# Live keys of a graph stage: two MAX8 rounds over 16 parts and one over the whole row, and 264 sorted candidates

## The chip, the cores and the metric

The kernel runs on one core of a Trainium2 chip. The metric is the device time of one launch in microseconds; the time of a kernel is the median of its runs.

## The reference

The kernel computes one tower: 64 images of 96 x 96 are turned by two levels of a Haar wavelet into 8 x 8 tokens, a class token is put in front (65 tokens of 64 features per image, 4160 nodes in all), four state-space layers with layer norms follow, and then a graph stage: attention over 262144 edges gives every node gates for four small expert networks, of which the best two count.

```python
h = _L0_tok_ref(x, W, b)                                    # 64 x 64 tokens
h = jnp.concatenate([cls_tok broadcast, h], axis=1)         # 64 x 65 x 64 -> 4160 nodes
h = h + _L0_attn_ref(_layernorm(h), ...)                    # four layers
h = h + _L0_ffn_ref(_layernorm(h), ..., edge_index)         # edges, gates, experts
```

`edge_index` is drawn from 0 to 16383, while there are only 4160 nodes. An edge whose target is beyond the nodes does nothing. One whose source is beyond them reads the last node, and is counted by another part of the kernel (`keep_last`). The edges with a target below 4160 and a source below 4159 are the live ones; these the kernel has to find, to order by target and to gather.

## The kernel before, in words

The edges lie as 128 rows (partitions) of 2048. VectorE makes one number of each edge, its key, that orders by target and then by source (`keys_dve`); an edge that is not live gets a key far below `LIVE`. Then it picks the live keys of each row, in three steps that the change touches:

- `take_round`, three times (`TAKE // 8` at line 2022): the row is cut into 16 parts of 128 keys; MAX8 takes the eight largest of each part (line 1069), and MATCH_REPLACE8 overwrites these in the part (line 1073). So 24 of each part, 384 candidates in a row, stand behind the 2048 keys in the tile `key`.
- `bounds_dve`: line 1089 takes the largest of the 16 twenty-fourth values of a row. If that is live in some row, a part may hold more live keys than were taken. The result, and the count of live keys, go through two transposes on TensorE (`bounds_pe`, lines 743 and 744), and VectorE makes flags and block counts of them (`ctl`), among them `more`, and `nbig`, the longest row in blocks of 32.
- `extract_dve`: with the flag at zero it sorts the candidates alone, four MAX8 and four MATCH_REPLACE8 to a block of 32 (lines 1126 and 1128); with the flag at one `order_dve` sorts over the whole tile, keys and candidates.

`classes_dve` then splits the sorted keys into target and source, waits for the tokens (line 1158, `tok_mm` 4, because its rows lie where the images were), and writes ten blocks of one-hot class rows (line 1168). TensorE adds these up block by block in `edges_pe` (lines 754 and 766), and `starts_dve` reads the counts from line 1173 on.

The order on the other engines is the program's own. TensorE: image rows (1947), `bounds_pe`, image columns (1953), tokens (1961), weight preparation (817 to 841), `edges_pe`, then the layers. ScalarE copies each product of the image maps out of the accumulators (1817, 1822). GpSimd spreads the token weights, marks the sources (`mark_sources`, line 1062, which VectorE waits for ahead of line 1093), and goes on when line 766 is done (line 921); later it gathers the node rows of the edges (line 915).

Of the kernel before, what the change touches and what calls it, by code (L numbers as in the profile page):

```python
# [19 lines left out]
ALU = mybir.AluOpType  # L20
ACT = mybir.ActivationFunctionType
X = mybir.AxisListType.X

P = 128
# [9 lines left out]
ECOL = EDGES // P  # L34
# [6 lines left out]
UPPER = 16  # L41
FIXED = 6
PARTS = 16
TAKE = 24
KEY0 = NODES // 2
DEAD = -4.0e9
LIVE = -1.0e8
# [68 lines left out]
def tower(nc, x, cls_tok, tok_W, tok_b, Win, bin_, Wout, bout, A, Bm, Cm, Dm, W_gat, att_src, att_dst,  # L116
          b_gat, ln_gamma, ln_beta, W1, b1, W2, b2, edge_index, c_step, c_eye, c_before, c_pick, c_wave,
          c_waver, out):
    with ExitStack() as ctx:
        def sb(name, shape, dt=F32):  # L120
            return ctx.enter_context(nc.sbuf_tensor(name, shape, dt))
# [86 lines left out]
        etmp = late[:, 3 * ECOL:4 * ECOL]  # L208
        gath = late[:, 0:CW * NF].rearrange("p (l f) -> p l f", f=NF)
        scans = gath  # L210
        key = sb("key", [P, ECOL + PARTS * TAKE])
        tabs = sb("tabs", [P, 2 * ECOL])
        cls_tab = tabs[:, 0:ECOL]
        lkey_tab = tabs[:, ECOL:]
# [72 lines left out]
        ecnt = sb("ecnt", [P, 8])  # L287
# [743 lines left out]
        def keys_dve(v):  # L1031


            keys = key[:, 0:ECOL]
            v.wait_ge(e_in[0], 16)
            v.wait_ge(e_in[1], 16)
            v.tensor_scalar(keys, raw[:, 1, :], float(NODES), float(NODES), ALU.min, ALU.mult)
            v.tensor_scalar(etmp, raw[:, 0, :], float(NODES - 1), DEAD, ALU.is_ge, ALU.mult)
            v.drain()
            v.scalar_tensor_tensor(srcf, raw[:, 0, :], float(NODES - 1), etmp, ALU.min, ALU.add)  # L1040
            v.drain()
            v.scalar_tensor_tensor(keys, keys, float(-KEY0 * NODES), srcf, ALU.add, ALU.add)
            v.drain()
            v.tensor_scalar(etmp, keys, float(KEY0 * NODES), DEAD, ALU.is_ge, ALU.mult)
            v.drain()
            v.tensor_tensor(keys, keys, etmp, ALU.add)
            v.memset(lkey_tab, 4 * DEAD)
            v.drain().then_inc(keys_ok, 1)
            v.tensor_scalar(srcf, keys, LIVE, 0.0, ALU.is_ge, ALU.add, accum_out=ecnt[:, 0:1])
# [15 lines left out]
        def take_round(v, k):  # L1065

            n = ECOL // PARTS
            for q in range(PARTS):
                v.max(key[:, ECOL + q * TAKE + 8 * k:ECOL + q * TAKE + 8 * k + 8], key[:, q * n:(q + 1) * n])  # L1069
            v.drain()  # L1070
            for q in range(PARTS):
                part, at = key[:, q * n:(q + 1) * n], ECOL + q * TAKE + 8 * k
                v.match_replace(part, key[:, at:at + 8], part, 4 * DEAD)  # L1073
            v.drain()

        def score_weights(v):

            v.wait_ge(w_in, 16 * (len(weight_dmas) + 1))
            tmp = junk[:, 0:4 * HE].rearrange("p (k q f) -> p k q f", k=2, q=2)
            for k in range(2):  # L1080
                v.tensor_tensor(tmp[:, k], wg2[:, :, HF], mid(att[:, k, :], 2), ALU.mult)
            v.drain()
            for k, part in enumerate((AS, AD)):
                v.reduce_sum(wg2[:, :, part], tmp[:, k].rearrange("p q (a b) -> p q a b", a=HEADS), axis=X)
            v.drain()

        def bounds_dve(v):

            v.tensor_reduce(ecnt[:, 6:7], key[:, ECOL + TAKE - 1:ECOL + PARTS * TAKE:TAKE], axis=X, op=ALU.max)
            v.drain().then_inc(ctl_mm, 1)  # L1090
            score_weights(v)
            v.wait_ge(far_ok, 1)
            v.scalar_tensor_tensor(lastkey[:, :], raw[:, 1, :], -1.0, code_a, ALU.mult, ALU.add)
            v.wait_ge(ctl_mm, 2)
            v.reduce_max(junk[0:1, 0:1], bank6[0:1, 0:P], axis=X)
            v.reduce_max(junk[0:1, 1:2], bank6[0:1, P:2 * P], axis=X)
            v.drain()
            v.tensor_scalar(ctl[0:1, 3:4], junk[0:1, 1:2], LIVE, None, ALU.is_ge)
            to_blocks(v, ctl[0:1, 0:1], junk[0:1, 0:1], BLK - 1, 4, 2)
            to_blocks(v, ctl[0:1, 2:3], junk[0:1, 0:1], BIG - 1, 5, 1)  # L1100
            to_blocks(v, ctl[0:1, 5:6], junk[0:1, 0:1], WIDE - 1, 8, 1)
            v.drain().then_inc(nblk_ok, 1)

        def order_dve(v, nbig, keys, start=0):

            with v.Fori(start, nbig) as i:
                for q in range(BIG // 8):
                    v.max(top[:, 8 * q:8 * q + 8], keys)
                    v.drain()
                    v.match_replace(keys, top[:, 8 * q:8 * q + 8], keys, 4 * DEAD)  # L1110
                    v.drain()
                v.tensor_copy(lkey_tab[:, bass.ds(i * BIG, BIG)], top[:, :])
                v.drain()

        def extract_dve(v, nbig):
            more = nc.vector.value_load(ctl[0:1, 3:4], min_val=0, max_val=1)
            with v.If(more == 1):
                order_dve(v, nbig, key[:, :])
            with v.Else():

                keys = key[:, ECOL:]
                for b in range(FIXED):
                    with v.If(nbig > b):
                        for q in range(BIG // 8):
                            best = lkey_tab[:, b * BIG + 8 * q:b * BIG + 8 * q + 8]
                            v.max(best, keys)
                            v.drain()
                            v.match_replace(keys, best, keys, 4 * DEAD)
                            v.drain()
                with v.If(nbig > FIXED):  # L1130
                    order_dve(v, nbig, keys, FIXED)
            v.drain()
# [129 lines left out]
        def to_blocks(v, out_i, in_f, less_one, shift, least):  # L1262

            v.tensor_scalar(out_i, in_f, float(less_one), None, ALU.add)
            v.drain()
            v.tensor_scalar(out_i, out_i, shift, None, ALU.logical_shift_right)
            if least:
                v.drain()
                v.tensor_scalar(out_i, out_i, float(least), None, ALU.max)
# [750 lines left out]
        def _(v):  # L2020
            keys_dve(v)
            for k in range(TAKE // 8):
                take_round(v, k)
            bounds_dve(v)
            nbig = nc.vector.value_load(ctl[0:1, 2:3], min_val=1, max_val=ECOL // BIG)
            extract_dve(v, nbig)
            nwide = nc.vector.value_load(ctl[0:1, 5:6], min_val=1, max_val=ECOL // WIDE)
            classes_dve(v, nwide, nbig)
# [144 lines left out]
```

## Time and profile before

| | us |
|---|---|
| median of 3 runs | 591.41 (591.25 to 593.65) |
| the profiled execution | 589.42 |
| its span | 587.5 |
| VectorE busy | 487.9 (83%) |
| GpSimd busy | 359.1 (61%) |
| TensorE busy | 336.8 (57%) |
| ScalarE busy | 244.9 (42%) |

The span goes from the first to the last instruction; the execution's time has what lies around it as well. Busy shares are means over stages that differ much. VectorE is the busiest, but has no single stage that sets the time: a reader follows the chain that ended last, in order of time, through the stage in question, and then looks at what each engine there waits for.

### The profile page before, as it was taken

How to read it: one execution, taken by the hardware profiler on the slowest of the kernel's cores; microseconds unless marked ns; L12 is line 12 of the kernel's file. 1: busy time of each engine (PE TensorE's matmuls, PEld its weight loads, DVE VectorE, ACT ScalarE, POOL GpSimd, SP SyncE). 2: the span in 40 equal slices, each digit the busy share in tenths (PEclk: the TensorE clock that was granted, in tenths of full speed). 3: DMA queues.
4: the chain of work that ended last, by engine and by line, in shares of the span. 5: the costliest groups of instructions: out<-in, count | busy, mean ns of one | idle time of the engine just before them, and what ended most of it. 6: DMA issues, size and time to landing. Idle time of an engine off the chain costs nothing.

```text
span 587.5 us, 7988 instructions
## 1 busy us (share of the span) xinstructions
PE 336.8 (57%) x2188; PEld 261.3 (44%) x2188; DVE 487.9 (83%) x1578; ACT 244.9 (42%) x604; POOL 359.1 (61%) x551
## 2 busy tenths in 40 slices
PE   0586998846747585608789999988687300000000
PEld 0581347845647585608655655757466300000000
DVE  3997879789999989997778999999995689434886
ACT  0122011042777767657622325977894200000332
POOL 3080000399999999950037777777776778777720
PEclk9999555857959596958855555766696555555555
DMA  9600000030000000001143322222121494112111
GB/s 258 128 12 1 0 1 2 3 143 2 0 2 1 1 2 1 2 1 34 42 138 51 47 42 42 31 31 36 20 39 21 78 271 114 8 10 63 11 42 36
DMA packets 39146, 25.93 MB, mean 44 GB/s; under 512 B 33130, under 2 KB 37179, under 8 KB 37815
## 3 DMA queue, kind: packets, MB, share of 16 engines
q1 hardware_dynamic: 31047, 22.68, 14.5%
q0 software_dynamic: 6304, 2.43, 5.1%
q10 hardware_dynamic: 1744, 0.25, 0.3%
q8 instruction: 18, 0.29, 0.2%
q14 instruction: 33, 0.27, 0.2%
HBM read 13.99 MB, written 11.35 MB: 43 GB/s over the span
## 4 chain that ended last, share of the span: by engine, by line
POOL 33%; DVE 27%; PE 15%; issue 13%; DVEq 4%; ACT 4%; DMA 2%; POOLq 1%; ACTq 0%; SPq 0%
POOL late L915 28%; DVE oh L1224 6%; POOL key L998 5%; PE wide L1961 4%; DVE xc L890 3%; DVE s L887 2%; DVE key L1073 2%; DVE u L900 2%; PE bank L754 2%; DVE s L894 2%; DVE key L1069 2%; PE wide L737 1%; DMA late<-in_edge_index 1%; PE wide L721 1%; ACT sq L712 1%
## 5 line engine op out<-in xcount | busy, mean ns | idle before, releaser
L915 POOL DMA_INDIRECT late<-node_tab,srci x164 | 166.0, 1012 | 95.4 <-issue 95.4
L649 PEld LDWEIGHTS wide<-w,oh 128*128 128x128 f32 x264 | 51.7, 291 | 46.7 <-issue 33.8
L938 POOL TENSOR_SCALAR spread_room<-spread_room,key 128x128 f16<-128x128 f16 x160 | 70.1, 460 | 1.6 <-issue 1.6
L935 POOL TENSOR_SCALAR late<-spread_room,key 128x128 f16<-128x128 f16 x160 | 69.9, 459 | 2.0 <-issue 2.0
L555 ACT ACTIVATE spread_room<-wlin,iota 128x160 bf16<-128x160 bf16 x198 | 64.6, 420 | 0.0
L721 PE MATMUL wide<-eye,u 128*128 128x128 f32 x112 | 23.7, 395 | 66.2 <-DVE u L900 60.6
L649 PE MATMUL wide<-w,oh 128*128 128x64 f32 x264 | 57.9, 389 | 6.4 <-ACT oh L688 6.4
L640 PE MATMUL wide<-uT,w 64*128 64x512 f32 (+1 forms) x72 | 57.6, 924 | 0.0
L721 PEld LDWEIGHTS wide<-eye,u 128*128 128x128 f32 x112 | 21.0, 212 | 68.3 <-DVE u L900 55.9
L1224 DVE SCALAR_TENSOR_TENSOR oh<-iota,late,bank 128x128 f16<-128x128 f32 x160 | 43.7, 334 | 0.0
L921 POOL TENSOR_SCALAR key<-tabs 128x160 f32<-128x160 f32 x1 | 0.3, 324 | 68.2 <-PE bank L766 68.2
L688 ACT ACTIVATE oh<-wide,b1c 128x512 f32<-128x512 f32 (+1 forms) x36 | 23.2, 647 | 40.8 <-PE wide L640 40.8
L1579 DVE COPY_PREDICATED late<-tabs,bank 128x768 f32<-128x768 uint16 x33 | 33.7, 1021 | 2.5
L1947 PE MATMUL wide<-waver,spread_room 96*96 96x32 f32 x128 | 20.7, 348 | 21.4 <-DMA pick<-c_pick 21.4
L515 DVE TENSOR_SCALAR spread_room<-bank 128x192 bf16<-128x192 bf16 x192 | 31.8, 241 | 0.2
L1947 PEld LDWEIGHTS wide<-waver,spread_room 96*96 96x96 f32 x128 | 20.6, 280 | 21.4 <-DMA pick<-c_pick 21.4
L614 ACT ACTIVATE key<-halves,key 128x193 f16<-128x193 f16 x80 | 28.6, 443 | 0.6 <-PE bank L792 0.6
L614 ACT ACTIVATE spread_room<-halves,key 128x193 f16<-128x193 f16 x80 | 28.2, 450 | 0.0
L677 ACT ACTIVATE late<-late 128x512 f32<-128x512 f32 (+1 forms) x2 | 1.0, 522 | 62.8 <-DVEq L1599 62.8
L1961 PE MATMUL wide<-spread_room 32*128 32x512 f32 x32 | 26.1, 1007 | 1.1 <-ACT spread_room L1822 1.1
L737 PE MATMUL wide<-wlin,uT 128*128 128x128 f32 x192 | 26.3, 287 | 0.0
L658 ACT ACTIVATE uT<-wide 128x512 f32<-128x512 f32 x28 | 16.7, 597 | 21.3 <-PE wide L721 21.1
(356 smaller groups left out, 914.2 us busy)
## 6 DMA issues: line engine op xcount, KB each, us to landing
spread_room<-ye_tab SPq DMA_DIRECT2D x4, 1056.0 KB, 11.3
ye_tab<-oh SPq DMA_DIRECT2D x64, 64.0 KB
late<-node_tab,srci POOLq DMA_INDIRECT x164, 4.0
spread_room<-in_x SPq DMA_DIRECT2D x4, 576.0 KB, 10.5
late<-in_edge_index SPq DMA_DIRECT2D x2, 1024.0 KB, 6.5
tab_save<-tabs SPq DMA_DIRECT2D x1, 2048.0 KB, 6.3
scan_tab<-late SPq DMA_DIRECT2D x1, 1536.0 KB, 6.0
h<-h_tab SPq DMA_DIRECT2D x1, 1056.0 KB, 8.0
```

The lines of the kernel that those rows point to most:

```text
L555: m = act.activation(hl[:, d], codes, ACT.Sign, bias=iota[:, d:d + 1], scale=-1.0)
L614: m = act.activation(rank_steps[g % 2][:, j, 0:CW + 1], halves[:, :], ACT.Sign, bias=rloc[:, c:c + 1], scale=-1.0)
L640: pe.matmul(wide[:, (k % 2) * 512:(k % 2) * 512 + n], w1[lo:lo + 64, e, :], rhs, start=True, stop=True).then_inc(hid_mm, 1)
L649: last = pe.matmul(wide[:, (2 + b) * 512 + H * r4:(2 + b) * 512 + H * r4 + H], hidT[:, b, P * r4:P * r4 + P], w2[:, e, :], start=True, sto ...
L721: last = (pe.transpose(wide[:, 128 * i:128 * i + 128], u[:, 2 * i:2 * i + 2, :], eye[:, :]) if i < 16 else pe.transpose(wide[0:64, 2048:20 ...
L915: pool.indirect_dma_start(gath[:, l, :], None, node_tab, bass.IndirectOffsetOnAxis(ap=srci[:, l:l + 1], axis=0)).then_inc(signal, 16)
L935: pool.tensor_scalar(lo_rows_[:, j, :], hi_rows[:, j, :], klo[:, c + j:c + j + 1], 0.0, ALU.mult, ALU.add)
L938: pool.tensor_scalar(hi_rows[:, j, :], hi_rows[:, j, :], khi[:, c + j:c + j + 1], 0.0, ALU.mult, ALU.add)
L1224: v.scalar_tensor_tensor(unused[:, j, :], iota[:, 0:P], cls[:, j:j + 1], base[:, :] if offsets is None else offsets, ALU.is_equal, ALU.mul ...
L1579: v.copy_predicated(adst[:, :, :], mid(place_m[:, s, :].bitcast(U16), HEADS), bc(node_dst[:, s, :], CW))
L1947: last = pe.matmul(wide[0:SIDE, (i % 4) * 512 + 32 * k:(i % 4) * 512 + 32 * k + 32], xs[:, 4 * i + k, :], waver[:, :], start=True, stop=True)
L1961: last = pe.matmul(wide[:, i * 512:i * 512 + 512], lhs, tokwd[:, g, :, :], start=(g == 0), stop=(g == 3))
```

## The change

`TAKE` becomes 16, so `take_round` runs twice and leaves 256 candidates. `bounds_dve` then takes one MAX8 over all 2048 keys of the row, as they stand after the replacements, and puts its eight values behind the candidates: 264 in a row (`PICKED`). The flag is made from the last of these eight, by a copy in place of the reduction. `extract_dve` sorts over 264 candidates; in the branch for too many live keys the eight values are first overwritten in the row. The tile `key` keeps its size (2048 + 3 x 128).

```diff
--- before.py
+++ after.py
@@ -41,7 +41,8 @@
 UPPER = 16
 FIXED = 6
 PARTS = 16
-TAKE = 24
+TAKE = 16
+PICKED = PARTS * TAKE + 8
 KEY0 = NODES // 2
 DEAD = -4.0e9
 LIVE = -1.0e8
@@ -208,7 +209,7 @@
         etmp = late[:, 3 * ECOL:4 * ECOL]
         gath = late[:, 0:CW * NF].rearrange("p (l f) -> p l f", f=NF)
         scans = gath
-        key = sb("key", [P, ECOL + PARTS * TAKE])
+        key = sb("key", [P, ECOL + 3 * P])
         tabs = sb("tabs", [P, 2 * ECOL])
         cls_tab = tabs[:, 0:ECOL]
         lkey_tab = tabs[:, ECOL:]
@@ -1086,7 +1087,9 @@
 
         def bounds_dve(v):
 
-            v.tensor_reduce(ecnt[:, 6:7], key[:, ECOL + TAKE - 1:ECOL + PARTS * TAKE:TAKE], axis=X, op=ALU.max)
+            v.max(key[:, ECOL + PARTS * TAKE:ECOL + PICKED], key[:, 0:ECOL])
+            v.drain()
+            v.tensor_copy(ecnt[:, 6:7], key[:, ECOL + PICKED - 1:ECOL + PICKED])
             v.drain().then_inc(ctl_mm, 1)
             score_weights(v)
             v.wait_ge(far_ok, 1)
@@ -1115,10 +1118,12 @@
         def extract_dve(v, nbig):
             more = nc.vector.value_load(ctl[0:1, 3:4], min_val=0, max_val=1)
             with v.If(more == 1):
-                order_dve(v, nbig, key[:, :])
+                v.match_replace(key[:, 0:ECOL], key[:, ECOL + PARTS * TAKE:ECOL + PICKED], key[:, 0:ECOL], 4 * DEAD)
+                v.drain()
+                order_dve(v, nbig, key[:, 0:ECOL + PICKED])
             with v.Else():
 
-                keys = key[:, ECOL:]
+                keys = key[:, ECOL:ECOL + PICKED]
                 for b in range(FIXED):
                     with v.If(nbig > b):
                         for q in range(BIG // 8):
```

## Rows read from the trace of the kernel before

**Rows 1.** The page's chain of work that ended last, shares of the span by engine.

```profile
POOL 33%; DVE 27%; PE 15%; issue 13%; DVEq 4%; ACT 4%; DMA 2%; POOLq 1%; ACTq 0%; SPq 0%
```

**Rows 2.** The chain in order of time, 0 to 150: start us, us, what.

```profile
39.68 1.07 DVE key L1069 x5
...
47.21 0.07 issue
47.28 0.19 DVE ecnt L1089
...
48.14 6.48 PE wide L1953 x8
...
55.71 26.06 PE wide L1961 x32
...
100.99 11.04 PE bank L754 x160
```

**Rows 3.** Timeline 47 to 60: start us, us, instruction [idle before <-releaser].

```profile
47.55 0.37 PE L743 MATMUL bank<-eye,ecnt 128*1 128x128 f32 x1 [5.44 <-DVEq L1090]
...
48.31 2.29 DVE L1093 SCALAR_TENSOR_TENSOR lastkey<-late,xc 128x2048 f32<-128x2048 int32 x1
```

**Rows 4.** Timeline 0 to 60: TensorE, ScalarE and GpSimd beside the selection.

```profile
21.42 20.69 PE L1947 MATMUL wide<-waver,spread_room 96*96 96x32 f32 x128 [21.42 <-DMA pick<-c_pick]
...
35.44 7.11 POOL L1062 TENSOR_SCALAR xc<-late 128x2048 f32<-128x2048 int32 x1 [0.26 <-issue]
...
42.15 0.27 ACT L1817 ACTIVATE spread_room<-wide 96x128 f32<-96x128 f32 x1 [1.01 <-PE wide L1947]
```

**Rows 5.** VectorE's groups, 20 to 112: busy us, mean ns | idle before.

```profile
L1126 DVE MAX8 tabs<-key 128x8 f32<-128x384 f32 x20 | 11.2, 561 | 3.6 <-issue 2.2
L1128 DVE MATCH_REPLACE8 key<-tabs,key 128x384 f32<-128x384 f32 x20 | 10.9, 543 | 0.0
```

**Rows 6.** Single lines: duration ns min/median/max, MAX8 of 2048, one-column copy.

```profile
L1454 DVE MAX8 conv<-lastkey x2: 2295/2295/2295, 350.3 to 355.1; 128x8 f32<-128x2048 f32 x2
...
L1211 DVE COPY ecnt<-ecnt x1: 132/132/132, 120.3 to 120.3; 128x1 f32<-128x1 f32 x1
```

**Rows 7.** VectorE's timeline, 54 to 113.

```profile
54.89 0.56 DVE L1126 MAX8 tabs<-key 128x8 f32<-128x384 f32 x1 [1.86 <-issue]
...
81.16 0.54 DVE L1128 MATCH_REPLACE8 key<-tabs,key 128x384 f32<-128x384 f32 x1
83.11 0.29 DVE L1141 TENSOR_SCALAR late<-tabs 128x256 f32 x1 [1.41 <-issue]
...
87.23 22.11 DVE L1168 TENSOR_TENSOR spread_room<-tabs,iota_h 128x2048 f16<-128x2048 f32 x10 [0.26 <-issue]
112.13 0.29 DVE L1173 COPY late<-bank 128x128 f32<-128x128 f32 x1 [2.78 <-PE bank L766]
```

**Rows 8.** Stretches of 3 us: busy of each engine, granted clock, DMA share, GB/s.

```profile
48.00:51.00 3.00, 3.00 (x5) 0.71 (x5) 2.92 (x5) 0.98 (x1) 0.00 (x0) 1.00 0.00 0
...
57.00:60.00 3.00, 3.00 (x5) 1.18 (x4) 2.71 (x7) 0.00 (x0) 0.00 (x0) 0.56 0.00 0
...
102.00:105.00 3.00, 3.00 (x31) 3.00 (x30) 3.00 (x3) 0.00 (x0) 0.00 (x0) 0.50 0.00 0
...
108.00:111.00 3.00, 3.00 (x58) 3.00 (x56) 1.34 (x1) 0.00 (x0) 0.00 (x0) 1.00 0.00 0
```

**Rows 9.** TensorE's weight loads in time, 20 to 84.

```profile
56.68 0.18 PEld L1961 LDWEIGHTS wide<-spread_room 32*128 32x128 f32 x1 [0.24 <-issue]
57.11 0.18 PEld L1961 LDWEIGHTS wide<-spread_room 32*128 32x128 f32 x1 [0.24 <-issue]
57.68 0.33 PEld L1961 LDWEIGHTS wide<-spread_room 32*128 32x128 f32 x1 [0.39 <-issue]
58.53 0.33 PEld L1961 LDWEIGHTS wide<-spread_room 32*128 32x128 f32 x1 [0.52 <-issue]
```

**Rows 10.** The chain in order of time, 255 to 345.

```profile
301.51 1.17 POOL late L915
```

## The prediction

> **What bounds the kernel now.** I read the page's chain first: no engine sets the whole time, it passes from VectorE to TensorE, back to VectorE for the layers and ends on GpSimd [rows 1]. So the stretch of the change has to be read by itself, in time order. There the chain runs through the three rounds of `take_round` on VectorE, the reduction at line 1089, the two small transposes of `bounds_pe` (743, 744), then line 1953, line 1961, the weight preparation and the class counts at line 754, which end with the marker matmul of line 766 at 100.99 + 11.04 = 112.03 [rows 2]. The reader is to see the hand-over at 47.55: TensorE stood idle for 5.4 us and what ended this was the drain behind line 1089 [rows 3]. `bounds_pe` stands in TensorE's program ahead of the column maps, so everything behind it, though it does not need the bounds, waits for the third round. The second view is VectorE's own timeline: its candidate sort (54.89 to 81.70), classes and class rows (87.23 to 109.34) run beside TensorE, and at the end VectorE waits 2.78 us for line 766 [rows 7]. So the sort is covered; the selection is not.
>
> **The change part by part, on the path to the bounds.** From the first MAX8 of the third round to the start of line 1089 it is 47.28 - 39.68 = 7.60 us [rows 2]. This round goes. So does line 1089's reduction, 0.19 us; its drain and the signal, 0.08 us to 47.55, stay as they are. In its place stand one MAX8 over 2048 keys, a drain and a copy of one column. The same MAX8 shape exists at line 1454: 2.295 us; a one-column copy takes 0.132 us [rows 6]; a drain between two dependent instructions costs about 0.07 us (47.21 to 47.28 [rows 2]). The new hand-over is 39.68 + 2.295 + 0.07 + 0.132 + 0.08 = 42.26 in place of 47.55: 5.29 us earlier.
>
> Can TensorE use all of it? Its image maps (line 1947) end at 21.42 + 20.69 = 42.11, and ScalarE's last copy of them starts at 42.15 and takes 0.27, to 42.42 [rows 4]. From the hand-over to line 1953 it is 48.14 - 47.55 = 0.59 us [rows 2, 3], so that line would come at 42.26 + 0.59 = 42.85, behind both. So 5.29 us arrive, with little more to be had: had the selection cost nothing, TensorE would still be busy until 42.11, so no more than 5.44 us could come of it. What is late next is then both at once, line 1947 and the bounds. On GpSimd the marks that VectorE waits for before line 1093 end at 35.44 + 7.11 = 42.55 [rows 4]; VectorE comes to that wait 0.76 us after the hand-over at the latest (line 1093 starts at 48.31 [rows 3], the hand-over is at 47.55), now at 43.02. It still finds them ready.
>
> **In the sort.** 20 MAX8 and 20 MATCH_REPLACE8 run over 384 candidates, 0.561 and 0.543 us each [rows 5]. From 384 to 2048 elements a MAX8 grows from 0.561 to 2.295 us [rows 5, 6], that is 1.04 ns an element, so 264 candidates save 120 x 1.04 = 0.125 us on each MAX8, and, taking the same slope for the replacement, as much there: 20 x 0.25 = 5.0 us on VectorE. I cost this at nothing in the sum. The work that hides it is line 1961 and the preparation behind it on TensorE. Worked out: the sort starts 5.29 us earlier, at 49.60, and ends after 26.81 - 5.0 = 21.8 us at 71.4; classes start 1.41 us later and the class rows after another 4.1 us, at 76.9; line 1158 lets them go when line 1961 is done, at 81.77 - 5.29 = 76.48. They end at 99.0. TensorE begins to count at 100.99 - 5.29 = 95.70, and takes the ten blocks one after another in 11.04 us [rows 2], so it wants the last block at about 105.6. VectorE is then 6.6 us ahead, where it was 110.9 - 109.34 = 1.6 us before. If the sort saved nothing, the 1.6 us would remain and the sum would be the same. Its worth shows only if TensorE gets faster there.
>
> **Code and the branch.** The added MATCH_REPLACE8 stands in the branch for too many live keys, which does not run here (rival four). The program loses 48 instructions of the third round on VectorE and gains four or so. Before the sort VectorE stands 1.86 us, before the classes 1.41 us, with no wait that the profile shows [rows 7]; these are the branches and register loads. I bound what the new layout does to them by -1.9 and +1.9 us, and take nothing: both lie beside TensorE's work, with 6.6 us of room.
>
> **TensorE's clock.** This is the unknown of size. In lines 1953 and 1961 each pass of 512 columns starts 0.85 us after the other (57.68, 58.53), but four of line 1961's took 0.43 us (56.68 to 57.11), with weight loads of 0.18 in place of 0.33 us [rows 9]. The granted clock was 0.56 in 57 to 60, that is it fell there from 2.4 to 1.2 GHz, while the engine was busy for all 3.00 us; it still stood at 0.50 in 102 to 105, in the class counts, and was back at 1.00 in 108 to 111 [rows 8]. The 1.00 in the row of 48 to 51 does not fit line 1953's pace, eight passes in 6.48 us [rows 2], which is that of the half clock; there I go by durations. The change shifts this stretch by 5.29 us and closes TensorE's gap before it. From the rows: if the four fast passes are lost, 4 x 0.425 = 1.7 us are lost; if there are as many again, 1.7 us are won. For the counts, 31 matmuls in 3.00 us at half and 58 at the full clock give 160 matmuls in 15.5 or 8.3 us against 11.04: +4.5 to -2.7 us. Nothing in the rows favours one side; I take zero, and the ends for the range.
>
> By the Trainium skill, "TensorE: Matmul & The Clock Gate", Part 1: The HAM clock gate, the half clock is the resting state, work lifts it and idleness brings it back, so closing a gap of 5.4 us should keep the engine fast. The trace here speaks against that reading for this stretch, since the clock fell in the middle of uninterrupted work [rows 8]. By that rule the time would be that of rival two.
>
> **The sum.** Behind 112.03 every piece of work that I followed hangs on line 766, VectorE's layers at once and GpSimd's scaling too; the chain later goes into the gathers of line 915, which begin at 301.51 [rows 10]. I found no load or other input with a date of its own after 43 us. So 5.29 us go through to the end: the profiled execution, with a span of 587.5 and 589.42 in all, would be 582.2 and 584.1. It was 2.0 us quicker than the median of 591.41, so I apply the difference to the median: 591.41 - 5.3 = **586.1 us**.
>
> **Rivals.** One, the shift arrives but the clock's pattern falls worse: the four fast passes gone (+1.7) and the counts lifted a little later (+1.2, a quarter of the bound): 589.0. For it: the clock changes in two places of this stretch. Against it: it can as well fall better, and the executions of one kernel vary by as much anyhow (591.25 to 593.65, and 589.42).
> Two, the closed gap keeps TensorE at 2.4 GHz. Line 1961 has 28 slow passes, so 28 x 0.425 = 11.9 us more; then VectorE is the bound: class rows ready at 99.0, sixteen matmuls of 11.04 / 160 = 0.07 us behind them, line 766 at 100.3, 11.7 us earlier: 579.7. For it, only that the gap goes; against it, the fall during work, and line 1947, 20.69 us of work without a gap, which did not lift it for line 1953.
> Three, the gap closes but something else holds TensorE, so that nothing comes: 591.4. Against it: the wait is shown as VectorE's drain alone, and the other two inputs are there at 42.42.
> Four, slower: some row keeps eight or more live keys beyond sixteen in each of its parts; then the new eighth value is live, the flag is one and `extract_dve` sorts whole rows. Its place is line 1118; each of the 20 rounds goes over 2312 elements, 2.295 + 264 x 0.00104 = 2.57 us twice and 0.24 us of loads and drains, 20 x 5.4 = 108 us in place of 21.8. That is 86 us on VectorE, some 80 of them past TensorE's work (6.6 us of room): 666. It decides from one row on. Counted in the input, a part holds 8.25 live keys on average; 9 of the 2048 parts hold more than sixteen, and the fullest row has three left over; the longest row has 158, in keeping with the 20 rounds seen [rows 5]. So the flag should stay zero.
>
> **How the numbers follow.** Forecast 0.76, one 0.12, two 0.04, three 0.05, four 0.03. The time given is the forecast's. 0.5% of 591.41 is 2.96 us, about what a measurement of this kernel can tell from no change; faster by more means below 588.45. That is the forecast but for an upper edge of 0.03, two, and a quarter of one: 0.73 + 0.04 + 0.03 = 0.80. The edge, the rest of one, and three make 0.17 for the same; four is the 0.03 of slower. The range takes in 586.1 with the clock's 1.7 us and the executions' spread on both sides, and reaches to rival one: 582.8 to 589.2.
>
> **What would show it.** Right: two groups of sixteen MAX8 and one MAX8 of 2048 at about 39.7; the wait of line 743 for VectorE near nothing; lines 1953 and 1961 some 5.3 us earlier; the sort's MAX8 at about 0.436 us; VectorE's wait for line 766 up from 2.78 to about 7.8 us; the gathers starting at about 296.2. Wrong: a MAX8 of over 2.4 us at that place, a pace of line 1961 other than 0.85 us, an idle TensorE after 42.3, whole-row instructions in the sort, or a gathers' start that did not move.

## The result and the profile after

The changed kernel takes 589.83 us (median of 20 runs, 584.98 to 591.28); the kernel before, in 20 runs beside it, 592.98 us (590.41 to 594.73). The ratio is 0.9938, 95% interval 0.9919 to 0.9956: 3.7 us faster (2.6 to 4.8), where 5.3 us was forecast, a ratio of 0.9911. The direction was right; 589.83 lies just outside the range of 582.8 to 589.2. The profiled execution of after has a span of 585.3 and 587.16 us in all; before had 587.5 and 589.42. So the profiled pair shows only 2.2 us. The page's chain of after, shares of the span by engine, against [rows 1]:

```profile
POOL 34%; DVE 28%; issue 13%; PE 13%; DVEq 4%; ACT 4%; DMA 2%; POOLq 1%; ACTq 0%; SPq 0%
```

TensorE's share of the path is two points smaller, and no engine has taken it over alone; as before, the stretch has to be read by itself. First the hand-over from VectorE to TensorE. The chain of waits of after, in order of time from 0 to 150 (start us, us, what; the first lines answer [rows 2]):

```profile
8.86 1.23 DVE key L1038
...
39.33 2.29 DVE key L1090
41.70 0.15 DVE ecnt L1092
41.94 0.37 PE bank L744
42.31 0.21 PE bank L745
42.52 3.57 PE wide L1958 x4
46.11 2.82 ACT spread_room L1827 x3
48.98 23.80 PE wide L1966 x32
...
92.00 11.58 PE bank L755 x160
```

The third round has gone. One MAX8 over 2048 keys starts at 39.33, and `bounds_pe` starts at 41.94, 2.61 us behind it; the prediction had 2.58. The whole lies 0.35 us earlier than the rest explains, because the edge load landed earlier in this execution: the first operation on its data (line 1038) starts at 8.86, before at 9.21. Counted from that operation, the hand-over comes after 41.94 - 8.86 = 33.08 us, and before after 47.55 - 9.21 = 38.34: **5.26 us earlier, 5.29 were predicted**. TensorE's side, from the timeline of 38 to 50 (start us, us, engine, line, instruction, idle before and its releaser; it answers [rows 3]):

```profile
41.94 0.37 PE L744 MATMUL bank<-eye,ecnt 128*1 128x128 f32 x1 [0.27 <-DVEq L1093]
...
42.96 2.29 DVE L1096 SCALAR_TENSOR_TENSOR lastkey<-late,xc 128x2048 f32<-128x2048 int32 x1
```

The wait of 5.44 us is now 0.27, and line 1096 (1093 before) finds its marks without a wait. The sort, in VectorE's groups of 20 to 112 (busy us, mean ns, idle before; it answers [rows 5]):

```profile
L1131 DVE MAX8 tabs<-key 128x8 f32<-128x264 f32 x20 | 8.7, 436 | 3.9 <-issue 2.6
L1133 DVE MATCH_REPLACE8 key<-tabs,key 128x264 f32<-128x264 f32 x20 | 8.4, 418 | 0.0
```

436 ns is the predicted 0.436 us, and the replacement saves the same 0.125 us: 5.0 us of VectorE, as worked out. VectorE's timeline of 48 to 107 (it answers [rows 7]):

```profile
49.20 0.44 DVE L1131 MAX8 tabs<-key 128x8 f32<-128x264 f32 x1 [1.85 <-issue]
...
73.21 0.29 DVE L1146 TENSOR_SCALAR late<-tabs 128x256 f32 x1 [1.82 <-issue]
...
77.32 22.11 DVE L1173 TENSOR_TENSOR spread_room<-tabs,iota_h 128x2048 f16<-128x2048 f32 x10 [0.25 <-issue]
103.67 0.29 DVE L1178 COPY late<-bank 128x128 f32<-128x128 f32 x1 [4.24 <-PE bank L767]
```

VectorE's halts before the sort and the classes are 1.85 and 1.82 us (1.86 and 1.41 before). VectorE waits 4.24 us for the counts in place of 2.78; they are read at 103.67 where it was 112.13, 8.46 us earlier. That is 3.2 us more than the hand-over's 5.26: 0.35 us from the load; the rest, 2.85, is TensorE's faster work in this execution, for which the next rows show the clock. The windows of after (us, then busy us and instructions of TensorE, weight loads, VectorE, ScalarE, GpSimd; granted clock; DMA) answer [rows 8]:

```profile
48.00:51.00 3.00, 2.02 (x5) 1.03 (x6) 1.30 (x4) 0.93 (x2) 0.00 (x0) 1.00 0.00 0
51.00:54.00 3.00, 3.00 (x7) 1.26 (x6) 2.46 (x10) 0.00 (x0) 0.00 (x0) 0.82 0.01 3
54.00:57.00 3.00, 3.00 (x5) 1.14 (x4) 2.63 (x9) 0.00 (x0) 0.00 (x0) 0.50 0.00 0
...
90.00:93.00 3.00, 3.00 (x30) 2.88 (x29) 3.00 (x3) 0.73 (x3) 0.00 (x0) 0.50 0.00 0
```

The clock still falls from 2.4 to 1.2 GHz in the midst of work, only some passes later: line 1966 takes 23.80 us for its 32 passes, against 26.06 for line 1961 of before. From the first column map to the end of that line it is 48.98 + 23.80 - 42.52 = 30.26 us, where before had 33.63 [rows 2]. But of 8.46 us only 2.2 are left in the span. Where the rest went can be read from a table of stages of the two profiles, in us: start of the column maps; VectorE's read of the counts; the last copy into the node table; the first and the last gather; the end of the span.

| kernel | columns | counts read | node copy | first gather | last gather | span |
|---|---|---|---|---|---|---|
| before | 48.1 | 112.1 | 295.6 | 301.5 | 561.6 | 587.5 |
| after | 42.5 | 103.7 | 288.0 | 294.7 | 559.0 | 585.3 |
| difference | -5.6 | -8.4 | -7.6 | -6.8 | -2.6 | -2.2 |

The gathers start at 294.7, earlier than the predicted 296.2 [rows 10]; the end does not. The layers gave back 0.8 us, the store of the node table another 0.8, the gather stream on GpSimd 4.2, the end 0.4. Two of these have rows of their own.

**The store.** The chain of after, 286 to 296:

```profile
287.98 0.66 DVE sq L2088
...
290.21 3.06 DMA node_tab<-sq
...
294.69 1.17 POOL late L916
```

and of before, 294 to 303:

```profile
295.61 0.66 DVE sq L2083
...
297.84 2.23 DMA node_tab<-sq
...
```

The same last piece of the node table takes 3.06 us to land in place of 2.23, and GpSimd's gathers wait for it. What moved in these microseconds, by queue (packets, MB, share of 16 engines), for after, 288.5 to 295:

```profile
q1 hardware_dynamic: 289, 0.55, 35.6%
q14 instruction: 1, 0.01, 0.3%
```

and for before, 296 to 302:

```profile
q1 hardware_dynamic: 318, 0.65, 41.1%
```

In after one packet of instructions is among the store's packets. The profile's name for this queue says that it is a piece of the program being loaded (33 such packets carry 0.27 MB in the whole span, so 8 KB each).

**The gather stream.** From the first gather to the last GpSimd is the path; a gather takes 0.94 us and 0.30 us to the next. The timeline of after, 373 to 379.5:

```profile
373.65 4.02 DVE L1526 TENSOR_SCALAR tabs<-tabs 128x192 bf16<-128x192 bf16 x33
373.93 3.86 POOL L916 DMA_INDIRECT late<-node_tab,srci  x1 [0.30 <-issue]
...
378.09 0.94 POOL L916 DMA_INDIRECT late<-node_tab,srci  x1 [0.30 <-issue]
```

One gather lasts 3.86 us, through the whole run of 33 comparisons on VectorE. In before's timeline (378 to 384) gathers of the usual length lie beside the same comparisons:

```profile
381.69 2.52 DVE L1521 TENSOR_SCALAR tabs<-tabs 128x192 bf16<-128x192 bf16 x19
381.94 0.94 POOL L915 DMA_INDIRECT late<-node_tab,srci  x1 [0.30 <-issue]
383.19 0.94 POOL L915 DMA_INDIRECT late<-node_tab,srci  x1 [0.30 <-issue]
```

The gather of 3.86 us makes 2.9 of the 4.2 us. Another 0.8 us is a gather beside the two-input sum of line 1589, which takes 1.24 us beside the same sum in before (line 1584). The timeline of after, GpSimd, 464 to 471:

```profile
467.54 2.04 POOL L916 DMA_INDIRECT late<-node_tab,srci  x1 [0.31 <-issue]
```

So three questions went to the chip: does the shift of 5.26 us carry to the end; is the packet of instructions the change's doing; is the slow gather?

### The profile page after: what moved, and what is told of

Read it like the earlier page. It is cut to its first block, busy times and chain, and to the rows that moved or that the text cites. A ratio compares the mean times of both kernels' runs of the same rounds, so it can differ in the third digit from the quotient of the medians.

```text
span 585.3 us, 7940 instructions
## 1 busy us (share of the span) xinstructions
PE 331.1 (57%) x2188; PEld 258.8 (44%) x2188; DVE 476.7 (81%) x1531; ACT 244.7 (42%) x604; POOL 366.0 (63%) x551
## 4 chain that ended last, share of the span: by engine, by line
POOL 34%; DVE 28%; issue 13%; PE 13%; DVEq 4%; ACT 4%; DMA 2%; POOLq 1%; ACTq 0%; SPq 0%
POOL late L916 29%; DVE oh L1229 7%; POOL key L999 5%; PE wide L1966 4%; DVE xc L891 3%; DVE s L888 2%; DVE u L901 2%; PE bank L755 2%; DVE s L895 2%; DVE key L1074 1%; ACT sq L713 1%; DMA late<-in_edge_index 1%; PE wide L722 1%; DVE key L1070 1%; DVE u L2068 1%
## 5 line engine op out<-in xcount | busy, mean ns | idle before, releaser
L916 POOL DMA_INDIRECT late<-node_tab,srci x164 | 170.0, 1037 | 94.5 <-issue 94.5
L936 POOL TENSOR_SCALAR late<-spread_room,key 128x128 f16<-128x128 f16 x160 | 72.3, 478 | 2.0 <-issue 2.0
L722 PE MATMUL wide<-eye,u 128*128 128x128 f32 x112 | 25.3, 419 | 69.8 <-DVE u L901 64.4
L722 PEld LDWEIGHTS wide<-eye,u 128*128 128x128 f32 x112 | 22.7, 224 | 71.3 <-DVE u L901 58.6
L1966 PE MATMUL wide<-spread_room 32*128 32x512 f32 x32 | 23.8, 929 | 1.1 <-ACT spread_room L1827 1.1
```

The lines of the kernel that those rows point to most:

```text
L722: last = (pe.transpose(wide[:, 128 * i:128 * i + 128], u[:, 2 * i:2 * i + 2, :], eye[:, :]) if i < 16 else pe.transpose(wide[0:64, 2048:20 ...
L916: pool.indirect_dma_start(gath[:, l, :], None, node_tab, bass.IndirectOffsetOnAxis(ap=srci[:, l:l + 1], axis=0)).then_inc(signal, 16)
L936: pool.tensor_scalar(lo_rows_[:, j, :], hi_rows[:, j, :], klo[:, c + j:c + j + 1], 0.0, ALU.mult, ALU.add)
L1966: last = pe.matmul(wide[:, i * 512:i * 512 + 512], lhs, tokwd[:, g, :, :], start=(g == 0), stop=(g == 3))
```

## The experiments

Every ratio below is against runs of the kernel before on the same chip (medians 590.67 to 591.25). None of these kernels leaves work out.

### The slow gather: b_even and a_even

The comparison of line 1521 (1526 in after) is made a form that also adds up its row into a column that nobody reads; each takes longer, and there is no run of short ones.

```diff
-                v.tensor_scalar(place_m[:, s, :], place_b[:, :], float(s), None, ALU.is_equal)
+                v.tensor_scalar(place_m[:, s, :], place_b[:, :], float(s), 0.0, ALU.is_equal, ALU.add, accum_out=junk[:, s:s + 1])
```

> The kernel before, with the 33 fast bf16 comparisons of chunk_places (the second loop over s) written in the slower form that also sums, like the first loop, whose rows stand beside undisturbed gathers. Theory F: the earlier hand-over goes through to the end in full, and what blurs it is one gather of GpSimd's stream that takes about 3 us longer (3.86 in place of 0.95 us in the profile of after) when it falls into those 33 comparisons, in some executions and not in others. Then the slow gather is gone from the trace, the spread of the executions shrinks by up to 3 us, and the median falls by 0 to 3 us. Rival R: the stream is even on average, and part of the shift is absorbed regularly further on; then median and spread are those of before.

> The changed kernel with the same slower comparisons. Theory F: 5.3 us (4.5 to 6) below b_even, ratio to before about 0.987, no gather of over 3 us in the stream except the one at the start of the expert sums. Rival R: about 3.2 us below b_even, as the changed kernel is below before.

Measured: b_even 589.64 us, ratio 0.9971 (0.9951 to 0.9990), with runs of 587.99 to 591.29, where the kernel before spread from 588.31 to 594.88. a_even 586.34 us, ratio 0.9900 (0.9856 to 0.9943). Neither profile has a slow gather beside the comparisons (gather streams of 260.0 and 259.6 us, against 264.3 in after); b_even has one of 1.73 us at 473.68, beside the sum of line 1584. By the ratios a_even lies 4.2 us below b_even, by the medians 3.3, and this difference is known to some 2.9 us each way: the pair does not tell the expected 5.3 us from the rival's 3.2. Nor is a narrower spread shown, since a_even's six runs go from 582.19 to 588.33. What does bear on the question are the kept profiles that have the fast comparisons. A gather of 1.56 to 3.86 us lies beside them in two of the four without the change (b_fold and b_order2, below) and in four of the seven with it (after, a_same, a_fold and a_late). So it is a loss of 0.6 to 2.9 us that some executions have and others don't, after's profile has it, and no run ties it to the change.

### Does the shift carry: a_late, a_wide, a_same, a_slack

a_late puts two unread MAX8 over 2048 keys ahead of the bounds copy. This hands over some 4.4 us later, and keeps all else of the change.

```diff
+            v.max(key[:, ECOL + PICKED:ECOL + PICKED + 8], key[:, 0:ECOL])
+            v.max(key[:, ECOL + PICKED + 8:ECOL + PICKED + 16], key[:, 0:ECOL])
```

> The changed kernel with two more MAX8 over 2048 keys ahead of the bounds, which nobody reads: the hand-over to TensorE comes 2 x 2.29 = 4.6 us later, all else alike. Theory F: 4.6 us above the changed kernel, ratio to before 1.000 to 1.003. Rival R: 2.5 to 3 us above the changed kernel, ratio about 0.998, since as much of a shift is lost on the way as was lost of the 5.3 us.

Measured: 591.05 us, ratio 0.9998 (0.9972 to 1.0024). From the edge load's first operation (9.36) to the hand-over (46.84) it is 37.48 us: 0.86 earlier than before, 4.40 later than after. The chain of a_late, 0 to 150:

```profile
9.36 1.23 DVE key L1038
...
46.84 0.37 PE bank L744
```

The gain is gone, with the sort's 264 candidates still in place.

a_slack has the same two instructions right behind the hand-over, where VectorE alone bears them.

> The changed kernel with two unread MAX8 over 2048 keys behind the hand-over, ahead of the weights of the scores: VectorE's sort, classes and class rows come 4.6 us later, TensorE's hand-over stays. By the room of 6.6 us worked out ahead, no change against a_same (within 1 us), the class rows end about 2 us before TensorE wants the last block. If the shorter sort carries part of the gain, or if VectorE's earlier start costs something, a_slack differs from a_same by 2 to 4.6 us up or down.

Measured: 586.40 us, ratio 0.9921 (0.9896 to 0.9946). The same 4.6 us of VectorE work cost the whole gain in front of the hand-over and nothing that can be told behind it.

a_wide is after with the sort over the 384 candidates of before.

```diff
+            v.memset(key[:, ECOL + PICKED:], 4 * DEAD)
...
-                keys = key[:, ECOL:ECOL + PICKED]
+                keys = key[:, ECOL:ECOL + 3 * P]
```

> The changed kernel with the sort over 384 candidates as before, the last 120 filled with dead keys. Both theories: VectorE sorts 5.0 us longer beside TensorE's tokens, and the time stays that of the changed kernel, ratio to before 0.992 to 0.996, VectorE's wait for the class counts back to about 3 us. If the shorter sort carries a part of the gain, the time is up to 5 us above the changed kernel.

Measured: 584.90 us, ratio 0.9900 (0.9865 to 0.9934). The sort's group is that of before again:

```profile
L1132 DVE MAX8 tabs<-key 128x8 f32<-128x384 f32 x20 | 11.2, 561 | 3.6 <-issue 2.3
```

a_same is after itself, timed beside a_slack.

> The changed kernel itself, on the chip of the other three, since a_wide with the longer sort came out at a ratio of 0.990 elsewhere and the changed kernel at 0.9938. Theory F (the shift of 5.3 us goes through in full, blurred by the executions): 0.988 to 0.9935. Rival R (part of it is absorbed regularly): 0.993 to 0.996.

Measured: 586.37 us, ratio 0.9915 (0.9888 to 0.9943). What follows from the four: the hand-over carries the gain, about one to one, and the shorter sort is worth nothing that can be measured; a_wide and a_same, timed on different chips, differ by 0.9 us, known to some 2.6 us each way.

### The packet of instructions: a_pad2 and b_pad2

The change takes some 45 instructions out of VectorE's program ahead of the node table's store. If this moved a load of instructions into that store, as many harmless instructions would move it out again (F2 in the expectations). a_pad2 is after with 45 one-column fills at the start of VectorE's program, where VectorE waits for the edge load anyway; b_pad2 is before with 83.

```diff
+            for c in range(83, 128):
+                v.memset(junk[:, c:c + 1], 0.0)
```

By the Trainium skill, "Vector Engine (DVE) Microarchitecture Reference", section 1.2, an instruction is exactly 64 bytes. By an estimate from that figure a packet of 8 KB is 128 instructions, so 83 more stand as 45 fewer (128 - 45 = 83).

> The changed kernel with 45 one-column fills of an unused tile at the start of VectorE's program, where it waits for the edges for 9 us, so that its later instructions stand again where they stood before the change (three instructions more in the branch, 48 fewer in front of it). In all six profiles of the changed kind 6.6 to 6.8 us pass from the last copy of the node rows to the first gather, in all three of the kind before 5.9; in the changed kind one 8 KB fetch of instructions lies among the packets of the node table's store. Theory F2: this fetch is VectorE's and its place follows from the length of the program; then the stretch is 5.9 us again, and the time 0.8 us below a_same (ratio about 0.990). Rival: the 0.8 us come from something else; the stretch stays at 6.7.

> The kernel before with 83 such fills, so that its VectorE instructions stand 128 minus 45 places further, which for fetches of 128 instructions is where they stand in the changed kernel. Theory F2: 6.7 us from the copy of the node rows to the first gather in place of 5.9, ratio 1.000 to 1.002. Rival: 5.9 us as before.

Measured: a_pad2 584.94 us, ratio 0.9897 (0.9868 to 0.9927); b_pad2 592.87 us, ratio 1.0033 (1.0014 to 1.0053). The rows are sharper than the times. The chain of a_pad2, 286 to 300:

```profile
291.60 2.24 DMA node_tab<-sq
```

and of b_pad2, 286 to 303:

```profile
296.76 3.04 DMA node_tab<-sq
```

with the queues of b_pad2 from 295 to 301.5:

```profile
q1 hardware_dynamic: 293, 0.57, 34.2%
q14 instruction: 1, 0.01, 0.3%
```

The 45 fills take the packet out of the store, and the store is back at 2.24 us; 83 fills put it into the store of the kernel before, where it was not. From the node copy to the first gather it is 5.9 us in the profiles of before, b_even, b_fold, b_order2 and a_pad2, and 6.6 to 6.8 in those of after, a_same, a_even, a_wide, a_slack, a_fold, a_late and b_pad2. The last piece of the store lands after 2.23 to 2.25 us in the first group and 3.01 to 3.06 in the second. That 83 fills do what 45 missing instructions did agrees with the 128; no third number was tried. Near the end VectorE halts in after, in the chain of 555 to 587,

```profile
571.03 0.43 issue
```

in a_same (0.43 us) and in b_pad2 (0.42 us, at 573.06), but neither in before nor in a_pad2. Together this is about 0.8 + 0.3 = 1.1 us of the path that the program's length decides. b_pad2 is slower by 2.0 us (0.8 to 3.1), which holds that sum, but lies above the expected 1.000 to 1.002 and does not price it. For in b_pad2 a packet of instructions also lies in the edge load (queues of 0 to 11):

```profile
q14 instruction: 1, 0.01, 0.2%
```

No other profile has an 8 KB packet there, and the load takes 8.99 us in b_pad2, where before has 7.96 and no other profile more than 8.12. So up to 1.0 us of its 2.0 may come from the start of the program; how much is not shown, since it is one execution.

### Is it the wait at all: b_order2

The kernel before, with `bounds_pe(pe)` moved behind the column maps in TensorE's program.

```diff
-            bounds_pe(pe)
             ...
+            bounds_pe(pe)
```

> The kernel before, with the two transposes of the bounds moved behind the column maps in TensorE's program: the hand-over no longer stops TensorE, the selection stays at three rounds. TensorE's 5.4 us of idleness go and line 1953 starts at about 42.5. By the sum of the prediction VectorE then gets its bounds at about 49.1 in place of 47.6, sorts until 83.2, writes class rows until 110.9, and TensorE, ready to count at 95.3, waits for it: line 766 at 112.0, so no gain, ratio 0.997 to 1.003. If the room between the engines is wider than I worked out: up to 5 us faster. If the closed gap keeps TensorE at the full clock, the token products (line 1961) take about 14 us in place of 24 to 26.

Measured: 589.45 us, ratio 0.9970 (0.9949 to 0.9991). The timeline of 40 to 75:

```profile
42.20 5.50 PE L1952 MATMUL wide<-spread_room,wave 96*32 96x512 f32 x8 [0.36 <-ACT spread_room L1817]
47.63 0.27 PE L743 MATMUL bank<-eye,ecnt 128*1 128x128 f32 x1
...
48.85 23.75 PE L1961 MATMUL wide<-spread_room 32*128 32x512 f32 x32 [0.84 <-ACT spread_room L1822]
```

TensorE's gap is closed and its columns come at 42.2, as in after. But the counts are read at 111.2, where before had 112.1: the chain of waits now runs on VectorE all through this stretch, with its third round, the long sort and the class rows. So 0.9 us is won there (the time says 1.8, 0.5 to 3.0): with before's work on VectorE, the closed gap alone brings little. With no gap in front, line 1961 still takes 23.75 us.

### A version that beats both: b_fold, a_fold, a_best2

A stretch of eight slow gathers stands in every profile. The timeline of before, GpSimd, 480 to 510:

```profile
485.79 0.95 POOL L915 DMA_INDIRECT late<-node_tab,srci  x1 [0.30 <-issue]
487.05 3.06 POOL L915 DMA_INDIRECT late<-node_tab,srci  x1 [0.31 <-issue]
490.41 1.96 POOL L915 DMA_INDIRECT late<-node_tab,srci  x1 [0.30 <-issue]
```

They lie beside the eight sums of `fold_experts`; two of VectorE's groups of before, 480 to 512:

```profile
L1328 DVE TENSOR_TENSOR spread_room<-spread_room,b2r 128x2112 f32<-128x2112 f32 x4 | 9.2, 2351 | 0.2 <-issue 0.2
L1331 DVE TENSOR_TENSOR spread_room<-spread_room 128x2112 f32<-128x2112 f32 x3 | 6.9, 2353 | 0.1
```

b_fold (before) and a_fold (after) cut each of the eight sums into four pieces; the first stands for all:

```diff
+            parts = [slice(0, 8), slice(8, 16), slice(16, 24), slice(24, SLOTS)]
...
-                v.tensor_tensor(ye[:, e], ye[:, e], mid(b2r[:, e, :], SLOTS), ALU.add)
+                for a in parts:
+                    v.tensor_tensor(ye[:, e, a], ye[:, e, a], mid(b2r[:, e, :], a.stop - a.start), ALU.add)
```

> The kernel before, with the eight sums of fold_experts over 2112 elements (2.3 us each) cut into four pieces each (0.7 us). In both traces the eight gathers that run beside them take 2 to 3 us in place of 0.95. Theory F, in which GpSimd's gather stream is the path from its first gather to its last and everything that slows one gather is paid in full: gathers there at 1.0 to 1.3 us, the last gather 7 to 9 us earlier, ratio to before 0.985 to 0.988. Rival: the stream isn't the path there (VectorE's sums are, or the transfers), or the gathers wait as long for 32 short sums as for 8 long ones: ratio 0.998 to 1.003.

> The changed kernel with the same cut sums. Theory F: 5.3 us (4 to 6.5) below b_fold, ratio to before about 0.977. Rival R: about 3.2 us below b_fold. If the stream isn't the path there: as a_same.

Measured: b_fold 582.59 us, ratio 0.9863 (0.9833 to 0.9893); a_fold 578.38 us, ratio 0.9783 (0.9756 to 0.9810). The difference of the two ratios is 0.0080, 4.7 us, known to some 2.4 us each way: the change is worth about as much on this base. A piece in a_fold, from VectorE's groups of 460 to 500, and a gather that starts beside the pieces:

```profile
L1335 DVE TENSOR_TENSOR spread_room<-spread_room,b2r 128x512 f32<-128x512 f32 (+1 forms) x16 | 10.1, 707 | 0.2 <-issue 0.2
```

```profile
489.89 1.40 POOL L916 DMA_INDIRECT late<-node_tab,srci  x1 [0.30 <-issue]
491.60 0.94 POOL L916 DMA_INDIRECT late<-node_tab,srci  x1 [0.30 <-issue]
```

a_best2 is a_fold with the slower comparisons and the 45 fills.

> The changed kernel with the cut sums, the slower comparisons and the 45 fills together. Theory F: the gains add, since each takes a delay off the same stream: about 8 us of the cut sums, 1 us on average of the comparisons, 0.8 us of the fetch, so 1 to 3 us below a_fold, ratio to before 0.973 to 0.977, with no gather of over 2 us in the stream and a narrower spread of the executions.

Measured: 578.63 us, ratio 0.9789 (0.9758 to 0.9820): no gain over a_fold, where 0.973 to 0.977 was expected, though the store is back at 2.25 us and there is no slow gather beside the comparisons. The span of its profile is 3.7 us shorter than a_fold's (575.9 against 579.6), but the medians don't follow. In this profile the part behind the last gather takes 27.6 us where it is 26.4 in a_fold; its last gather lands after

```profile
548.33 3.71 DMA key<-scan_tab,endi
```

against 2.4 us in before and after. In these microseconds 140 packets of SP's queue are moving, and in after's last landing one; the only issue of that queue there is the store of the result, 535.5 KB. That a stream which ends early runs into this store is one reading; it rests on one execution, and why the medians are equal is left open.

## Why the prediction was right and wrong

**The hand-over, right.** 5.26 us against 5.29, and the same 33.08 us from the edge load's first operation in after, a_same and a_pad2. The cap also held: line 1952 and the bounds are now late together. Line 744 waits 0.27 us.

**The sort at nothing, right.** It became shorter by the predicted 5.0 us, and a_wide, which takes this back, is as fast (0.9900 against 0.9915 for a_same, intervals overlap). Its cover, VectorE's wait for the counts, was thinner than forecast in after's profile, 4.24 us in place of 7.8, because line 1966 ran faster there; in a_same it is 6.59 us and in a_pad2 7.44. b_order2 shows the other side: when TensorE runs ahead and VectorE keeps its old work, VectorE sets the time.

**The shift goes through to the end, right in kind.** a_late against a_same and a_wide shows 4.4 us of hand-over worth 4.9 to 5.8 us by the ratios, and 3.6 us against the first measurement of after, with intervals of 1.9 to 2.6 us each way. No load with a date of its own held it up.

**Code and the branch, wrong: the step of the mechanism that failed.** The prediction took the new layout of the program at nothing, since both halts that it looked at lie beside TensorE's work. Those halts did that: 1.85 and 1.82 us, covered. But the 45 missing instructions moved every later load of VectorE's program too, and one of them landed in the store of the node table, which has no cover: 0.8 us, and 0.3 us more in a halt near the end. The bound of 1.9 us was wide enough; it was laid beside the wrong stretch. 5.26 - 1.1 = 4.2 us would give a ratio of 0.9929, inside the interval of each time that after was measured. In a_pad2, where the packet is out of the way, the ratio is 0.9897 (0.9868 to 0.9927), which holds the forecast's 0.9911, though the times alone can't tell 0.9897 from 0.9915.

**The base of the sum, mis-sized.** The gain was taken from 591.41, a median of three runs (591.25 to 593.65). Twenty runs gave 592.98. This is 1.6 of the 3.7 us by which 586.1 missed; the load in the store and the halt are about 1.1, and the other 1.0 us or so is inside the interval of the gain; no run gives it a cause.

**The spread, too narrow.** The range counted TensorE's clock and three runs. Unseen were the gather that lasts through the comparisons (0.6 to 2.9 us in six profiles, none in the others) and the landing of the edge load, which moves everything behind it: 7.33 us in b_fold to 8.12 in a_late, without b_pad2.

**The clock, at zero.** From the first column map to the end of line 1966 it is 30.26 us in after, but 33.63 in a_same, which is the same kernel, and 33.63 in before; a_late, with its late hand-over, has 30.27. b_fold, which is the kernel before in this stretch, has 30.32 (53.99 + 23.77 - 47.44). Both lengths occur in both kinds, so the 3.4 us belong to the execution, not to the change.

**The rivals.** One (the clock falls worse, 589.0): the number is near, the cause not, since neither profile of the changed kernel is slower than before in that stretch (30.26 and 33.63 us against 33.63), and the counts take 11.58 and 10.33 us against 11.04. Two (the closed gap keeps 2.4 GHz): refuted by after's windows and by b_order2, where the passes have no gap in front and take 23.75 us, as b_fold's do with it (23.77). By the rule of the Trainium skill cited there ("TensorE: Matmul & The Clock Gate", Part 1) this line should have stayed fast; in this stretch the runs don't agree. Three (nothing comes) is refuted by a_late against a_same. Four (whole rows are sorted): the sort's rows show 264 candidates. Two slips in the prediction's arithmetic change nothing: a quarter of 4.5 is 1.1 in rival one, not 1.2, and 99.0 + 16 x 0.07 is 100.1 in rival two, not 100.3.

## What to carry to other kernels

What ends a wait between two engines can be priced closely from the rows (here 5.29 us against 5.26), and shown by putting the same work before and behind the hand-over. A change of the program's length moves every later load of instructions on that engine: look for a store or a hand-over without cover further on, and try as many idle instructions as were removed before believing a small gain or loss. Where GpSimd's gathers are the path, cut VectorE's long two-input sums beside them: here that was worth more than the change.

## What the runs showed of the hardware

**Gathers beside VectorE.** A gather that lies beside a two-input f32 sum of 2112 elements (2.35 us) takes 1.96 to 3.06 us in place of 0.94; beside sums of 0.7 us, 0.94 to 1.40. Cutting the sums took 8.1 us off the kernel before (6.3 to 9.9). That the gather waits for the sum is read from the coincidence and from this cut; no row names VectorE as what holds it. The Trainium skill, "SBUF — State Buffer", section "Who interferes with whom", says that VectorE and GpSimd share an SBUF port pair and that a VectorE instruction with two SBUF inputs gets in the way of a GpSimd instruction that reads SBUF. The trace agrees as far as the length goes: the delay, 1.0 to 2.1 us, is within the length of one sum, and shrinks with it. The same section infers that such a sum does not hold up GpSimd's making of DMA descriptors. The trace speaks against this, in so far as the rows that grew here are those in which GpSimd issues a DMA. The same section lists `tensor_scalar` as able to enter the modes that take the pair for a whole instruction, but not in the form that also writes its accumulator. That is in keeping with the 3.86 us gather of after and with b_even and a_even, which have none beside the comparisons; that one gather lasts through 33 instructions is more than the section says.

**Who comes first.** The same comparisons pass beside gathers of 0.94 us in one execution and hold one for 3.86 us in another. One such draw is more than a third of what this change moves, so a single profiled pair (2.2 us here) is a poor measure of it.

**Loads of instructions.** One packet of 8 KB among 289 others made the landing of a small store 0.8 us later. The stretch from the node copy to the first gather is as much longer in all eight profiles whose VectorE program stands that way at this place. Left open: a gap of 3.1 to 3.3 us ahead of the 114th gather in every kernel, for which no row gives a cause.
